# A transformer layer on eight cores: plain fp32 output product, fp32 latent, split K0 and a new call order

### Which function is being tuned?

```python
def _forward(x, w_q, b_q, w_down, b_down, w_up, b_up, w_o, b_o, qn_w, kn_w, gate_w, gate_b):
    q = (x @ w_q + b_q).reshape(b, t, HEADS, HEAD_DIM)          # 16 heads of 128, DIM 256
    kv = (x @ w_down + b_down) @ w_up + b_up                    # latent of 64, 4 key/value heads
    k, v = ...
    q, k = _apply_rotary(_rmsnorm(q, qn_w), emb), _apply_rotary(_rmsnorm(k, kn_w), emb)
    ...
    # head 0, first 64 dims: each query keeps its 64 best keys; the mask holds for all heads
    idx = jax.lax.top_k(s, SEL_TOPK)[1]
    ...
    scores = jnp.tanh(scores / SOFTCAP) * SOFTCAP
    scores = scores + _alibi_bias(HEADS, t)[None] + amask
    y = jnp.einsum('bhqk,bhkd->bhqd', softmax(scores), v)
    gate = jax.nn.sigmoid(jnp.einsum('bhtd,hde->bhte', y, gate_w) + gate_b[None, :, None, :])
    return (y * gate).transpose(0, 2, 1, 3).reshape(b, t, HEADS * HEAD_DIM) @ w_o + b_o

x = _layernorm(x + _forward(x, ...))
# FFN: 256 -> 1024 -> 256, weights made ternary, exact gelu
x = _layernorm(x + ffn(x))
```

### What was edited?

The output product is plain fp32 for all heads, so `split_weight`, `split_gated` and the hi/lo tiles are gone. The latent is one fp32 tile of 64 rows with a row of ones, and `w_up` has `b_up` as its 65th row: one fp32 product in place of two fp32r ones. The keys of group 0 are two units of two blocks and come ahead of q0. The query bias rows are loaded as a row, split by ACT and POOL into partitions 0 and 32 of a zeroed tile and added by a product over 128 rows; q0 adds its bias in fp32. The norm weights are loaded once and spread over the partitions by PE. Gate tanh of the late heads is written in place in PSUM, and the loops are replaced by written-out call lists with another order, also in the FFN.

```diff
-UNITS = [("q0",), ("K", 0), ("Q", (1, 2, 3), 0), ("Q", (1, 2, 3), 1)]
+UNITS = [("K", 0, 0), ("K", 0, 1), ("q0",), ("Q", (1, 2, 3), 0), ("Q", (1, 2, 3), 1)]
...
-        latA = sb("latent_T_hi_lo", [P, T], F32R)
-        latB = sb("latent_T_hi_ones", [LATENT + 2, T], F32R)
+        wup = sb("w_up_and_bias", [LATENT + 1, 2 * NK])
+        lat = sb("latent_T_and_ones", [LATENT + 1, T])
...
-            for part in range(2):
-                sp.dma_start(brow_q[part:part + 1, :].bitcast(F32), bhl[:, part, 0:NQ // P].bitcast(F32)).then_inc(brow_in, 16)
...
+                act.dma_start(brow_in[:, 0:NQ], small[:, NSMALL:NSMALL + NQ // P]).then_inc(bias_in, 16)
...
+                    nc.scalar.activation(brow_q[0:1, HD:NQ], brow_in[:, HD:NQ], ACT.Copy).then_inc(bias_hi, 1)
...
+                    nc.gpsimd.tensor_tensor(brow_q[32:33, HD:NQ], brow_in[:, HD:NQ], brow_q[0:1, HD:NQ].bitcast(F32),
+                                            ALU.subtract).then_inc(bias_lo, 1)
...
-                if s in SPLIT_OUT:
-                    n = SPLIT_OUT.index(s)
...
-                        for y_part, w_part in ((0, 0), (0, 1), (1, 0)):
-                            m = mm(o_ps[:, DIM * j:DIM * (j + 1)], ygs[:, s % 2, y_part, P * j:P * (j + 1)], wos[:, n % WO_SLOTS, w_part, :],
-                                   False, False)
...
+                pe.wait_ge(yg_done, s + 1)
+                for j in range(NQT):
+                    m = mm(o_ps[:, DIM * j:DIM * (j + 1)], yg[:, s % 2, P * j:P * (j + 1)], wo[:, s, :], False, s == HEADS - 1)
...
-            warm_up()
-            latent()
-            for _ in range(BRIDGE):
-                mm(ps[:, 5, 0:P], ones[:], ones[:], True, True)
-            project(0)
-            project(1)
...
+            warm_up(8)
+            norm_rows()
+            warm_up(6)
+            latent(0)
+            latent(1)
+            warm_up(6)
+            project_keys(0)
+            project_keys(1)
+            project_first()
+            project(3)
+            project(4)
+            turn(0)
...
+            first_layer(0, 0)
+            first_layer(1, 0)
+            first_layer(0, 1)
...
```

More of the change, by code:

```diff
@@ L515, in _, with out_weights, residual_rows, ffn_weights @@
+            def out_weights():
+                sp.dma_start(wo[:], w_o).then_inc(wo_in, 16)
+            def residual_rows():
+                sp.dma_start(res[:], rows).then_inc(res_in, 16)
+            def ffn_weights():
+                sp.wait_ge(projected, NU)
+                sp.dma_start(wraw[:, 0, :], w1).then_inc(w1_in, 16)
+                sp.dma_start(wraw[:, 1, :], w2).then_inc(w2_in, 16)
+            def store(j):
                 sp.wait_ge(y_done[j], 1)
                 sp.dma_start(out[P * j:P * (j + 1), :], y[:, j, :]).then_inc(y_out, 16)
+            row_trig()
@@ L517, in _ @@
+            first_up_weights()
+            x_half(0)
+            x_half(1)
+            key_trig()
+            identity()
+            wq_rest(1)
+            causal()
+            up_weights()
+            wq_rest(2)
+            gate_weights()
+            out_weights()
+            wq_rest(4)
+            wq_rest(3)
+            off_diagonal()
+            distance()
+            residual_rows()
+            ffn_weights()
+            store(0)
+            store(1)
             sp.wait_ge(y_out, 16 * NQT)
@@ new lines, in latent, with bank_free @@
+            def latent(k):
+                pe.wait_ge(xk_in[k], 16)
+                m = mm(v_ps[0:LATENT, :], wdn[:, k, 0:LATENT], xkT[:, k, :], k == 0, k == KD - 1)
+                if k == KD - 1:
+                    m.then_inc(lat_mm, 1)
+            def bank_free(i):
+                if UNIT_BANK[i] == 1:
+                    pe.wait_ge(key_tables, 4)
+                    pe.wait_ge(row_tables, 4)
+                users = [n for n in range(i) if UNIT_BANK[n] == UNIT_BANK[i]]
+                if users:
+                    before = users[-1]
+                    if before < DIRECT:
+                        pe.wait_ge(squared, before + 1)
+                        pe.wait_ge(cos_done[before], 1)
+                        pe.wait_ge(sin_done[before], 2)
+                    else:
+                        pe.wait_ge(copied, before - DIRECT + 1)
@@ new lines, in project_first @@
+            def project_first():
+                pe.wait_ge(wq_in[0], 16)
+                pe.wait_ge(bias_in, 32)
+                for j in range(NQT):
+                    o = unit_psum(2)[:, HD * j:HD * (j + 1)]
+                    for k in range(KD):
+                        mm(o, xqT[:, k, P * j:P * (j + 1)], wq_piece(0)[:, k, :], k == 0, False)
+                    m = mm(o, ones[0:1, :], brow_in[:, 0:HD], False, True)
+                m.then_inc(projected, 1)
+            def project(i, half=None):
+                heads, j = UNITS[i][1:]
+                o, n, first = unit_psum(i), len(heads), HD * heads[0]
+                if half != 1:
+                    bank_free(i)
+                piece = 1 + heads[0] // GROUP
+                pe.wait_ge(wq_in[piece], 16)
+                for k in range(KD) if half is None else (half,):
+                    mm(o, xqT[:, k, P * j:P * (j + 1)], wq_piece(piece)[:, k, :], k == 0, False)
+                if half != 0:
+                    if i == 3:
+                        pe.wait_ge(bias_lo, 1)
+                    mm(o, onesr[:], brow_q[:, first:first + HD * n], False, True).then_inc(projected, 1)
@@ new lines, in tail_bridge, with layer_bias, second_residual, first_layer @@
+            def tail_bridge(n):
+                for _ in range(n):
+                    mm(ps[:, 6, 0:P], ones, ones, True, True)
+            def layer_bias(j):
+                if j == 0:
+                    pe.wait_ge(yq_done, HEADS)
+                mm(f_ps[j], onesr[:], brow[:, DIM:2 * DIM], True, False)
+            def second_residual(j):
+                mm(f_ps[j], ident, x1[:, j, :], False, False)
+            def first_layer(f, part):
+                if f == 0 and part == 0:
+                    pe.wait_ge(ternary_done, 2 * CHUNKS)
+                if part == 0 and f >= HSLOTS:
+                    pe.wait_ge(h_done, f - HSLOTS + 1)
+                o = ps[:, H_BANKS[f % HSLOTS], 0:TQ]
+                for k in range(KD):
+                    if f == 0:
+                        pe.wait_ge((xh_done, xl_done)[part], k + 1)
+                    m = mm(o, w1q[:, k, P * f:P * (f + 1)], (xh, xl)[part][:, k, :], part == 0 and k == 0, part == 1 and k == KD - 1)
+                if part == 1:
+                    m.then_inc(h_mm, 1)
@@ new lines, in _ @@
+            project_first()
+            project(3)
+            project(4)
+            turn(0)
+            project_keys(5)
+            turn(1)
+            project(6)
+            turn(2)
+            selection_scores(0)
+            selection_scores(1)
+            project(7)
+            values_of(0)
+            turn(3)
+            project_keys(8)
+            scores(0)
+            project(9)
+            project(10)
+            turn(4)
+            project_keys(11)
+            values_of(1)
@@ new lines, in _ @@
+            scores(1)
+            turn(5)
+            values_of(2)
+            project(12, 0)
+            project(12, 1)
+            values_of(3)
+            scores(2)
+            project(13)
+            turn_mask(0)
+            turn_mask(1)
+            scores(3)
+            turn(6)
+            values(0)
+            values(1)
+            turn(7)
+            turn_y(0)
+            values(2)
+            gate(0)
+            turn(8)
+            pair_scores(4)
+            turn_y(1)
@@ new lines, in _ @@
+            values(3)
+            turn(9)
+            gate(1)
+            pair_scores(6)
+            turn_y(2)
+            output(0)
+            gate(2)
+            values(4)
+            turn_y(3)
+            turn(10)
+            values(5)
+            output(1)
+            gate(3)
+            pair_scores(8)
+            turn_y(4)
+            turn(11)
+            output(2)
+            values(6)
+            gate(4)
+            values(7)
+            turn_y(5)
+            pair_scores(10)
@@ new lines, in _ @@
+            turn(12)
+            gate(5)
+            output(3)
+            values(8)
+            turn_y(6)
+            turn(13)
+            output(4)
+            gate(6)
+            values(9)
+            turn_y(7)
+            pair_scores(12)
+            gate(7)
+            values(10)
+            turn_y(8)
+            output(5)
+            gate(8)
+            pair_scores(14)
+            turn_y(9)
+            output(6)
+            values(11)
+            gate(9)
+            output(7)
@@ new lines, in _ @@
+            turn_y(10)
+            values(12)
+            turn_y(11)
+            gate(10)
+            output(8)
+            output(9)
+            gate(11)
+            turn_y(12)
+            values(13)
+            output(10)
+            gate(12)
+            turn_y(13)
```

(374 more changed lines are left out.)

628 lines of the change are left out of this document (216 added, 412 removed).

### What did one profiled run look like?

How to read it: one execution, slowest core, us unless ns; L and a number is a source line. 1 busy time by engine, 2 the same in 40 slices (tenths; PEclk the granted TensorE clock), 3 DMA queues, 4 the chain that set the end, 5 groups by cost and what they waited for, 6 DMA issues and landing times.

```text
span 145.8 us, 2365 instructions; the slowest of 8 cores (137.2 to 145.8 us)
## 1 busy us (share of the span) xinstructions
PE 127.9 (88%) x733; PEld 101.0 (69%) x733; DVE 105.3 (72%) x244; ACT 80.1 (55%) x235; POOL 82.0 (56%) x93
## 2 busy tenths in 40 slices
PE   7662999999989999999999987599789689999950
PEld 7142844943475658698989966599789579788950
DVE  2118663069999738788969999996897978673961
ACT  3032242651879698796887848296646443505601
POOL 4000265399599999873782977639549586210010
PEclk9997555555999999999999999999999999999995
DMA  5899999850000000077000000000000000000002
GB/s 136 136 295 322 316 263 333 303 178 9 0 0 0 2 0 0 0 272 308 2 0 0 4 2 0 0 0 4 0 0 0 4 0 0 0 0 4 0 0 72
DMA packets 3899, 10.81 MB, mean 74 GB/s; under 512 B 1328, under 2 KB 1840, under 8 KB 3376
## 3 DMA queue, kind: packets, MB, share of 16 engines
q1 hardware_dynamic: 3456, 9.99, 22.0%
q10 hardware_dynamic: 432, 0.68, 2.2%
HBM read 10.38 MB, written 0.26 MB: 73 GB/s over the span
## 4 chain that ended last, share of the span: by engine, by line
PE 49%; issue 18%; DVE 11%; POOL 10%; DMA 7%; ACT 1%; SPq 1%; POOLq 1%; DVEq 0%; ACTq 0%
PE psum L522 44%; DMA h_hi_lo<-biases_hi_lo 5%; POOL w_o_hi_lo L1300 4%; PE psum L605 3%; POOL y_gated_hi_lo L1323 2%; DMA bias_columns<-in_small 2%; DVE softcapped L1121 2%; POOL rope_tables L1314 2%; DVE rotation_terms L443 2%; PE psum L690 2%; DVE rotation_terms L457 1%; DVE y_gated L1173 1%; SPq L497 1%; POOL rotated L469 1%; DVE ternary_weights L1151 1%
## 5 line engine op out<-in xcount | busy, mean ns | idle before, releaser
L522 PE MATMUL psum<-V_and_twos,probs 128*128 128x129 f32 x192 | 24.1, 275 | 0.0
L522 PEld LDWEIGHTS psum<-V_and_twos,probs 128*128 128x128 f32 x192 | 22.7, 192 | 0.0
L522 PE MATMUL psum<-x_queries_T_and_w_q 128*128 128x512 f32 (+2 forms) x40 | 21.1, 658 | 1.5 <-DMA x_queries_T_and_w_q<-in_x_wq 1.5
L837 ACT ACTIVATE squares<-psum 128x128 bf16<-128x128 f32 x48 | 12.7, 290 | 11.2 <-PE psum L522 11.1
L469 POOL TENSOR_TENSOR rotated<-rotation_terms 128x512 f32<-128x512 f32 (+2 forms) x12 | 14.8, 1234 | 7.1 <-DVE rotation_terms L443 4.9
L1323 POOL TENSOR_TENSOR y_gated_hi_lo<-y_gated,y_gated_hi_lo 128x256 fp32r<-128x256 f32 x11 | 10.6, 963 | 12.0 <-DVE y_gated_hi_lo L1177 12.0
L1283 POOL TENSOR_SCALAR mean_squares<-sum_squares 128x4 f32<-128x4 f32 (+2 forms) x13 | 4.3, 332 | 21.4 <-ACT squares L837 20.8
L1121 DVE SCALAR_TENSOR_TENSOR softcapped<-distance,softcapped 128x640 f32<-128x640 f32 x16 | 14.6, 918 | 0.1
L1285 POOL TENSOR_TENSOR rstd<-mean_squares,minus_half 128x4 f32<-128x4 f32 (+2 forms) x13 | 13.4, 1033 | 1.1
L522 PE MATMUL psum<-w_o_hi_lo,y_gated_hi_lo 128*128 128x256 f32 x66 | 10.8, 299 | 3.3 <-DVE y_gated_hi_lo L1177 2.3
L522 PE MATMUL psum<-qT_hi_lo,kT_hi_lo 128*128 128x512 f32 (+3 forms) x72 | 13.2, 332 | 0.0
(11 more groups left out here) (116 smaller groups left out, 297.6 us busy)
## 6 DMA issues: line engine op xcount, KB each, us to landing
w_o<-in_w_o SPq DMA_DIRECT2D x1, 2048.0 KB, 18.0
x_queries_T_and_w_q<-in_w SPq DMA_DIRECT2D x2, 1024.0 KB, 7.7
x_queries_T_and_w_q<-in_x_wq SPq DMA_DIRECT2D x3, 512.0 KB, 8.5
gate_w<-in_gate_w SPq DMA_DIRECT2D x1, 1024.0 KB, 12.1
x_keys_T_and_w_down<-in_x_down SPq DMA_DIRECT2D x2, 320.0 KB, 5.0
w_up_twice<-in_w_up SPq DMA_DIRECT2D x1, 512.0 KB, 11.6
softcapped<-in_trig SPq DMA_DIRECT2D x1, 384.0 KB, 9.1
x_queries_T_and_w_q<-in_x_wq ACTq DMA_DIRECT2D x1, 384.0 KB, 10.2
```

Of the source, the lines that this page charges most:

```text
L522: return pe.matmul(o, lhsT, rhs, start=start, stop=stop, skip_group_check=True)
L837: m = nc.scalar.activation(sq[:, i % 2, HD * n:HD * (n + 1)], unit_psum(i)[:, HD * n:HD * (n + 1)], ACT.Square, accum_out=ssq[:, i, n:n + 1])
```

### What were the times without the change?

| | |
|---|---|
| measured, three runs | 146.44, 147.21, 147.90 us, median 147.21 |
| the profiled execution, span of its slowest core (core 2) | 145.8 us |
| busy, share of span | PE 88%, DVE 72%, POOL 56%, ACT 55% |
| chain that ended last | PE products L522 44%, issue 18%, bias DMA `h_hi_lo<-biases_hi_lo` 5%, POOL `w_o_hi_lo` L1300 4%, POOL `y_gated_hi_lo` L1323 2% |

### What happened to the run time?

The edit saved 8.8% of the run time.

The changed kernel takes 134.44 us (median of 4 runs, 134.29 to 134.65) against 146.82 us before (median of 4, 146.24 to 147.90): a ratio of 0.912, with a 95% interval of 0.904 to 0.920, 12.4 us less. The profiled execution measured 134.49 us, with a span of 132.4 us on its slowest core.

The account below looks back on a forecast made before the run. PE was taken to bound the kernel, through its clock after the start and how well it is fed while head outputs are made. Start, head stage and FFN tail: 147.2 - 4 - 4 - 1 = 138.2 us; predicted 138.0, range 132.0 to 144.0.

Parts of the forecast that it names:

- Head stage: Where head outputs are made: without the split, DVE's and POOL's relief gives back 4 us of PE idle time.
- a third would stay: Head stage: of some 6 us of PE idle time up to 122 us, only 4 us were to come back.
- the plain product is nearly free on PE: Head stage: split records took PE 0.98 us a head, against 1.0 us for a plain fp32 head's four records.
- Start: Slowest core's half-clock stretch, 20 to 34 us: 4 of some 7 us of full-clock work were to be won.
- the drop: PE's clock at 0.50 after the start on the slowest core; expected to become rarer or shorter, not to vanish.
- The named reason: Start: the clock fell after PE waited for bias rows returning by DMA after their split; the change removes this wait.
- The way to the other side: Start: longer PE gaps, all cores at half clock to about 40 us, head stage gains nothing: about 150 us; slower 0.06.
- The tail: FFN at the kernel's end: its finer order was to save 1 us, a guess.

### Why was the prediction right, and where it fell short?

The kernel went from 146.8 to 134.4 us, 12.4 us less; forecast were 9 (138.0 us, with a range of 132 to 144). The main cause is the output product. With the hi/lo split of its operands for heads 3 to 13 put back into an otherwise changed kernel (with the old loop order in both) the time was 141.8 in place of 135.0 us: 6.8 of the 12.4 us. The second cause is PE's clock after the start.

**Head stage: the mechanism was right, its size too small.** Forecast were 4 us, as what POOL and DVE would give back of some 6 us of PE idle time, while a third would stay; 6.8 were measured. Two things were mis-sized.
- The share that comes back. From head 0's exp to the layer norm variance PE was idle for 6.2 us on the slowest core before. With the split alone left out of that kernel, a core that came into the stage equally late was idle for 0.2 us, with the same 67.5 us of PE work: nearly all of the 6 us was the split's. On cores that came into the stage early the idle time fell from 7.9 to 1.9 us, 6.0 again. In the changed kernel the split put back makes it 7.6 in place of 2.0 us, on all cores alike: 5.6 us.
- The waits also cost clock, which had no term. With the split back PE waited 2.3 us for it, from 84 to 86 us on the slowest core, then ran slower, and the granted clock from 80 to 90 us was 0.83; its busy time grew by 1.5 us, and that of the two cores that kept full clock not at all.

After the change PE is idle for 2.1 us of the stage, which looks like the third that was to stay. That is luck: these are other waits, which a core that came late did not show, and 6.2 less 2.1 compares a late core with an early one. The chain after the change is PE alone from 58 to 115 us.

**That the plain product is nearly free on PE held.** It took 0.99 us a head against 0.98 for the three fp32r products. The Trainium skill, "FP8 and Floating Point Precision", section "TensorE Precision Notes", has true fp32 as four passes through the array. Taking one pass for each fp32r product, an estimate from this would make it a third dearer. The records do not show that price: an fp32r product of 256 columns took 0.164 us of busy time, so three take 0.49, and a plain one took 0.497. The measurement decides.

**Start: 4 us forecast, and about that measured, by a cause that was only half shown before.** On the slowest core the first copy of selection scores came at 26.1 in place of 30.1 us. In the kernel before, 22 more warm-up products, and nothing else, brought this mark from 23.0 to 30.1 us on the eight cores to 22.6 to 25.5, so the late cores were late through the clock, and filling PE's gaps kept it. The forecast that the drop would be rarer or shorter and would not vanish held: 0.72 for the stretch from 14 to 20 us on three cores after, 0.79 from 20 to 28 us on one. On the slowest core after it was the first rise that came late: the clock shown is 1.00 from the beginning, but until some 14 us its products took about twice their later time (twelve warm-up records 2.93 us, then 1.60). The Trainium skill, "TensorE: Matmul & The Clock Gate", section "What's actually happening", says that the slow clock is the default state and activity releases it; the traces agree: the first twelve warm-up records took 2.93 us on every core before and as many of the same kind 1.50 us at 9 us on the slowest, and its rows at 0.50 follow stretches in which PE waited for a DMA.
The named reason, the bias DMA taken off the path, was one gap of several (1.6 us beside 1.5 us for the w_q load and 1.8 for x), and no run takes it out alone. With 6 in place of 20 warm-up products the changed kernel took 136.2 us: warm-up is worth 1.7 us. On its slowest core the products ran at about half speed until 23 us, against 36 us on the slowest core before, so the other changes at the start shorten the stretch too.
The way to the other side, longer gaps in the new order and some 150 us, did not come: the latest first copy of selection scores was 4.0 us earlier than before.

**The tail: 1 us guessed, 0.5 measured** (12.3 to 11.8 us between the two variances). With 6.8 us for the split and 0.5 here, 5.1 of the 12.4 us are left for the start and for what stays open below.

**What the forecast did not weigh: the new order.** It was not given a price in the head stage, rightly: the old loops in the changed kernel took 135.0 us at the same ratio, 0.912. What stays open is some 2 us. The kernel before with both the extra warm-ups and the plain product took 137.2 us (ratio 0.926). The traces suggest two parts, but no run isolates them. The slowest core of that run lost clock in the head stage (0.98, 71.4 us; the cores at full clock took 69.7). And in the changed kernel PE has 63.8 us of work between first exp and first variance, against 67.8 on those full-clock cores: the work of the last projections is done ahead, while DVE selects the keys, and delays the first exp of the slowest core by only 2.7 us. Which of the start's parts (the two K0 units, the fp32 latent, the later loads) does it was not tried.

### What carries over to other kernels?

Where three reduced products replace one full one, count the split too: here the three products cost PE no more than the one, but the split cost DVE, ACT and POOL some 31 us of work (5.7, 4.5 and 20.8), and as the calls of every engine stand in a fixed order PE waited 5.6 us more. On eight cores look at each core's clock first: if the slowest core is the one that lost its clock, fill its gaps, and read idle times from a core that kept it, since a late core hides part of the waiting. Check the clock row against the time of equal products, above all in the first 20 us. A new order of calls is worth testing alone: in the stage that had lost its bottleneck it was worth nothing.

### What was not expected of the hardware?

Three fp32r products and one fp32 product of 128x256 cost PE the same, 0.49 and 0.50 us. The clock row can read 1.00 while products run at half speed: with few warm-up products the slowest core took 2.93 and 2.76 us for products that took it 1.56 and 1.45 in the changed kernel, and read 1.00 in both. And the clock could also fall late, while PE was busy: with the extra warm-up products alone, cores 2 and 3 were granted 0.81 from 60 us on and ended at 143.1 and 142.0 us, the other six at 137.0 to 139.7. A pair of cores of one die had a mean clock of 0.88 in four of that kernel's six executions, and in two of six with the plain output product alone 0.86 to 0.88. No execution of the changed kernel shows such a pair, and why it comes was not tried.
